# The end of a transformer kernel: its last two feed-forward passes and the output normalisation laid out in programs of their own

**Profiler page.** The page is one execution under the profiler, slowest core; times in us unless marked ns, Lnnn a source line. Parts: engine busy times, 40 slices in busy tenths (PEclk is TensorE's granted clock), DMA queues, the critical chain, the costliest instruction groups (busy, mean ns, idle before and its releaser), DMA issues.

```text
span 1875.1 us, 48824 instructions
## 1 busy us (share of the span) xinstructions
PE 1737.4 (93%) x19865; PEld 997.8 (53%) x19866; DVE 1703.3 (91%) x1775; ACT 1327.6 (71%) x2363; POOL 1203.0 (64%) x892
## 2 busy tenths in 40 slices
PE   8999997688999999999999999999999999999886
PEld 2233322355656565556565655565656556655553
DVE  6788976899999999999999999999999999999954
ACT  0465665577778778777887787778877887778742
POOL 3011114799687767876877787769776787777721
PEclk8699999799999999999999999999999999999899
DMA  5121201000101010110011000110101010001001
GB/s 163 53 60 54 62 27 38 7 10 17 44 16 41 16 27 13 45 43 17 10 27 47 24 31 15 28 44 16 42 17 28 12 48 16 16 9 29 12 12 28
DMA packets 61702, 59.12 MB, mean 32 GB/s; under 512 B 12928, under 2 KB 52096, under 8 KB 61488
## 3 DMA queue, kind: packets, MB, share of 16 engines
q1 hardware_dynamic: 61488, 56.09, 10.5%
HBM read 32.80 MB, written 4.39 MB: 20 GB/s over the span
## 4 chain that ended last, share of the span: by engine, by line
PE 52%; DVE 35%; issue 8%; ACT 3%; DMA 1%; SPq 0%; POOL 0%; DVEq 0%; POOLq 0%; ACTq 0%
PE ps_o L1190 9%; PE ps_g L1134 7%; PE ps_g L1178 7%; DVE rot L1484 6%; DVE ss L1462 6%; PE ps_s L1165 5%; DVE rcos L1470 4%; PE ps_g L1220 4%; DVE ss_max L1440 3%; PE ps_f L1230 3%; PE ps_g L1143 3%; DVE PT L1456 3%; PE ps_s L367 3%; DVE den L1448 3%; PE ps_o L384 3%
## 5 line engine op out<-in xcount | busy, mean ns | idle before, releaser
L1020 POOL TENSOR_TENSOR rsin<-qk,scaled_tab 128x1024 f32<-128x1024 f32 x192 | 455.5, 2394 | 26.0 <-issue 26.0
L1134 PE MATMUL ps_g<-wqk,xs 128*128 128x512 f32 x768 | 404.1, 609 | 10.5 <-ACT qk L1308 5.4
L1190 PE MATMUL ps_o<-zT,M 128*128 128x256 f32 x1536 | 350.6, 382 | 0.0
L1353 ACT COPY zT<-ps_g 128x512 f32<-128x512 f32 x384 | 196.6, 598 | 208.2 <-PE ps_g L1178 208.2
L1190 PEld LDWEIGHTS ps_o<-zT,M 128*128 128x128 f32 x1536 | 291.6, 191 | 72.8 <-issue 35.6
L1143 PEld LDWEIGHTS ps_g<-ident,rot 128*128 128x128 f32 x1536 | 191.2, 142 | 232.1 <-issue 147.4
L1044 POOL TENSOR_TENSOR Pl<-Pl,rden_l 128x1024 f32<-128x1024 f32 x96 | 184.5, 1922 | 167.5 <-DVE rcos L1477 153.3
L1308 ACT COPY qk<-ps_g 128x512 f32<-128x512 f32 x376 | 223.1, 594 | 67.0 <-PE ps_g L1134 55.5
L1143 PE MATMUL ps_g<-ident,rot 128*128 128x128 f32 x1536 | 232.4, 275 | 27.1 <-ACT xnT L1366 24.7
L1470 DVE TENSOR_TENSOR rcos<-qk,scaled_tab 128x2048 f32<-128x2048 f32 x96 | 225.8, 2352 | 10.2 <-DVE rot L1484 0.5
L1477 DVE TENSOR_TENSOR rcos<-rcos,rsin 128x2048 f32<-128x2048 f32 x96 | 221.8, 2310 | 9.9
(11 more groups left out here) (141 smaller groups left out, 2723.4 us busy)
## 6 DMA issues: line engine op xcount, KB each, us to landing
wqk<-in_wqk SPq DMA_DIRECT2D x24, 256.0 KB, 4.4
xs<-xF SPq DMA_DIRECT2D x168, 32.0 KB, 1.9
Q<-q_parts SPq DMA_DIRECT2D x48, 96.0 KB
K<-k_parts SPq DMA_DIRECT2D x48, 96.0 KB
xw<-xw SPq DMA_DIRECT2D x96, 48.0 KB, 1.9
wvT<-in_wvT SPq DMA_DIRECT2D x6, 512.0 KB, 4.3
wo<-in_wo SPq DMA_DIRECT2D x6, 512.0 KB, 5.1
scaled_tab<-in_tab SPq DMA_DIRECT2D x24, 128.0 KB
```

The lines of the kernel that those rows point to most:

```text
L1020: nc.gpsimd.tensor_tensor(r4[:, :, :, e, :], n4[:, :, :, 1 - e, :], sin[:, :, :, e, :].broadcast_to([128, 2, H, DH // 2]), ALU.mult).then_ ...
L1134: nc.tensor.matmul(bank_g("qk", T, j)[:], xs[:, it % 2, W + 128 * t:W + 128 * t + 128], wqk[:, S * j:S * j + S], start=True, stop=True).th ...
L1190: last = nc.tensor.matmul(ps_o[:, 0:256], M[(it // B) % 2][:, h, :], zT[:, h, 256 * half:256 * half + 256], start=h == 0, stop=h == H - 1)
L1353: nc.scalar.copy(zT[:, :, q0:q0 + W], full_g("z", T, w)[:].rearrange("p (h q) -> p h q", h=H)).then_inc(g_free, 1)
```

**Timings so far.**

| | before |
|---|---|
| median of 3 runs | 1878.55 us (1876.88 to 1880.65) |
| profiled execution | 1876.92 us, span 1875.1 us |
| PE busy | 1737.4 us (93%) |
| DVE busy | 1703.3 us (91%) |
| ACT busy | 1327.6 us (71%) |
| POOL busy | 1203.0 us (64%) |
| chain that ended last | PE 52%, DVE 35%, issue 8%, ACT 3% |
| granted clock, 1812 to 1830 us of the span | 0.81 |
| granted clock, 1830 to 1845 and 1845 to 1860 us | 1.00, 1.00 |

**Reference program.**

```python
def reference(x, ...):
    x = _layernorm(x + _L0_attn_ref(x, ...), axis=-1)
    x = _layernorm(x + _L0_ffn_ref(x, ...), axis=-1)
    return x

def _L0_ffn_ref(x, Wqkv, q_scale, k_scale, Wo, ln_g, ln_b, W1, b1, W2, b2):
    for i in range(DEPTH):                                   # DEPTH = 6
        x = attn_layer(shift_tokens(x), Wqkv[i], q_scale[i], k_scale[i], Wo[i]) + x
        x = ffn_layer(shift_tokens(x), ln_g[i], ln_b[i], W1[i], b1[i], W2[i], b2[i]) + x
    return x

def attn_layer(x, Wqkv, qs, ksc, Wo):                        # 16 heads of 64
    q, k, v = split(x @ Wqkv)
    q, k = rotate(l2norm(q) * qs), rotate(l2norm(k) * ksc)   # scaled rotary tables
    out = local_attention(q, k, v)                           # windows of 32, own and earlier one
    return out @ Wo

def ffn_layer(x, g, bln, W1, b1, W2, b2):
    xn = (x - mu) / jnp.sqrt(var + 1e-05) * g + bln
    a, gate = jnp.split(xn @ W1 + b1, 2, -1)                 # 341 columns each
    return a * jax.nn.gelu(gate, approximate=False) @ W2 + b2

def shift_tokens(t):                                         # second half of the features from the token before
    a, s = jnp.split(t, 2, -1)
    s = jnp.pad(s, ((0, 0), (1, 0), (0, 0)))[:, :-1]
    return jnp.concatenate([a, s], -1)
```

**Patch.** The slots end with tile 95. Behind them each engine has a written-out program for the end (`drain`).

- GpSimd multiplies the last tile's P by 1/sum before it works on the norm of pass 22.
- TensorE does the second part of the attention output of the first half of pass 23 ahead of the last tile's z. It does the other half of that output as two products of 128 columns each, one for each tile, ahead of the gates of pass 22; before it was one product of 256 columns behind those gates.
- The shifted copy of x for the last feed-forward pass is made by four ScalarE copies, not by two DMAs.
- The value products of the passes 22 and 23 go into ps_f, ps_o, ps_f in turn, not all into ps_f. The table of Gelu is loaded once.
- The last feed-forward output, its residual, its transposes back, its sum, norm and store are done in two halves of 256 tokens. The sum and norm of batch 2 are ahead of the last hidden products on VectorE.

The diff, cut:

```diff
--- before.py
+++ after.py
@@ -702,26 +702,24 @@
 ALWAYS = 57 * 1024 + 256
 AHEAD = 4
 NG = 4
-SLOTS = range(-AHEAD - 1, NTILE + 2 * NT)
+SLOTS = range(-AHEAD - 1, NTILE)
 
 
 FFN_SLOT = {"ln": 7, "gate": 8, "value": 9, "out": 10}
-FIN_SLOTS = (98, 99, 100, 102)
-NORM_SLOTS = (99, 100, 101, 102)
+LAST, SECOND = NIT - 1, NIT - 2
+FINAL = [(b, range(NT * b, NT * b + NT)) for b in range(B - 1)] + [(B - 1, range(NT * B - NT, NT * B - 2)), (B - 1, range(NT * B - 2, NT * B))]
 
 
 def ffn_at(op, T):
 
     for it in range(max(0, T // NT - 3), min(NIT, T // NT + 1)):
-        if NT * it + FFN_SLOT[op] - (it == NIT - 1) == T:
+        if NT * it + FFN_SLOT[op] == T:
             return it
 
 
 def out_chunks(T):
 
     it, t = divmod(T, NT)
-    if it == NIT and t in (1, 2):
-        return [(NIT - 1, 1, 0), (NIT - 1, 1, 1)] if t == 1 else []
     it, half, part = ((it - 1, 0, 1), (it - 1, 1, 0), (it - 1, 1, 1), (it, 0, 0))[t]
     return [(it, half, part)] if 0 <= it < NIT else []
 
@@ -740,16 +738,13 @@
         table[name] = len(table)
 
     for T in SLOTS:
-        if ffn_at("ln", T) not in (None, NIT - 1):
...
             for k in range(3):
...
                 use(g, "qk", T + AHEAD, j)
@@ -771,6 +766,16 @@
         if 0 <= T - 1 < NTILE - 1:
             for w in range(4):
                 use(g, "z", T - 1, w)
+    for w in range(4):
+        use(g, "z", NTILE - 1, w)
+    use(o, "attn", LAST, 1)
+    for it in (SECOND, LAST):
+        use(g, "xn", it)
+        for k in range(3):
+            use(g, "gate", it, k)
+            use((f, o, f)[k], "hidden", it, k)
+        use(o, "out", it)
+    use(f, "out", LAST)
     return g, o, f
...
+        SLOT_B = range(0, NTILE)
...
@@ -980,11 +986,12 @@
                     for n in ("cols", "w1", "w2"):
                         load(layer, n)
 
-            shift2(NIT - 1)
-            for b in range(B):
-                sp.wait_ge(c_norm, NT * (b + 1))
-                sp.dma_start(out[b].rearrange("(t p) d -> p t d", p=128), y_fin[:, NT * b:NT * b + NT, :]).then_inc(c_out, 16)
-            sp.wait_ge(c_out, 16 * B)
+            for b, tiles in FINAL:
+                first, behind = tiles[0], tiles[-1] + 1
+                sp.wait_ge(c_norm, behind)
+                rows = slice(128 * (first - NT * b), 128 * (behind - NT * b))
+                sp.dma_start(out[b, rows].rearrange("(t p) d -> p t d", p=128), y_fin[:, first:behind, :]).then_inc(c_out, 16)
+            sp.wait_ge(c_out, 16 * len(FINAL))
 
...
             def slot(T):
...
-                if ffn_at("ln", T) is not None:
+                if ffn_at("ln", T) not in (None, SECOND):
                     rstd_of(ffn_at("ln", T))
-                if T in FIN_SLOTS:
...
             part = Kept()
             part.clear, part.first_tables, part.clear_rest, part.slot = clear, first_tables, clear_rest, slot
             dense.gpsimd(pool, part)
             for T in SLOT_B:
                 slot(T)
+            normalise(NTILE - 1)
+            rstd_of(SECOND)
+            last_rstd(0)
+            last_rstd(1)
+            rstd_of(LAST)
+            for i in range(2, len(FINAL)):
+                last_rstd(i)
 
...
             def ffn_in(it):
-                final = it == NIT - 1
-                if final:
+                if it == LAST:
                     pe.wait_ge(sub_done, NTILE)
-                ps = keep.ps_2[:, 1, :] if final else bank_f("ln", it)
-                pe.wait_ge(xs2_moved, 32 * (it + 1))
+                    pe.wait_ge(last_xs2, 4)
+                    ps = keep.ps_2[:, 1, :]
+                else:
+                    ps = bank_f("ln", it)
+                    pe.wait_ge(xs2_moved, 32 * (it + 1))
                 for t in range(NT):
                     last = nc.tensor.transpose(ps[:, 128 * t:128 * t + 128], xs2[:, 128 * t:128 * t + 128], ident[:])
-                last.then_inc(l_full if final else f_full, 1)
+                last.then_inc(l_full if it == LAST else f_full, 1)
...
             def ffn_values(it, k):
                 c0, m = 128 * k, FC[k]
-                nc.tensor.matmul(bank_f("hidden", it, k)[0:m, :], w1[:, c0:c0 + m], xnT[:], start=True, stop=True).then_inc(f_full, 1)
+                if ("hidden", it, k) in fi:
+                    nc.tensor.matmul(bank_f("hidden", it, k)[0:m, :], w1[:, c0:c0 + m], xnT[:], start=True, stop=True).then_inc(f_full, 1)
+                else:
+                    nc.tensor.matmul(bank_o("hidden", it, k)[0:m, :], w1[:, c0:c0 + m], xnT[:], start=True, stop=True).then_inc(o_full, 1)
 
             def ffn_out(it):
-                ps = bank_f("out", it)
                 pe.wait_ge(ld["w2"], 16 * (it // B + 1))
+                ps = bank_o("out", it) if it == SECOND else bank_f("out", it)
+                pe.wait_ge(f_free, fi["hidden", it, 2] + 1)
                 for k, m in enumerate(FC):
                     last = nc.tensor.matmul(ps[:], w2[0:m, k, :], hid[0:m, k, :], start=k == 0, stop=k == len(FC) - 1)
-                last.then_inc(f_full, 1)
...
-            def last_transposes(b):
-                pe.wait_ge(f_free, fi["out", NIT - B + b] + 1)
-                pe.wait_ge(sub_done, NTILE)
-                if b:
-                    pe.wait_ge(c_sum, b)
-                for t in range(NT):
-                    last = nc.tensor.transpose(keep.ps_2[:, 0, 128 * t:128 * t + 128], x[:, b * S + 128 * t:b * S + 128 * t + 128], ident[:])
+                last.then_inc(o_full if it == SECOND else f_full, 1)
+
+            def last_out(half):
+                ps = (bank_o, bank_f)[half]("out", LAST)
+                pe.wait_ge(f_free, fi["hidden", LAST, 2] + 1)
+                for k, m in enumerate(FC):
+                    last = nc.tensor.matmul(ps[:, 0:256], w2[0:m, k, :], hid[0:m, k, 256 * half:256 * half + 256],
+                                            start=k == 0, stop=k == len(FC) - 1)
+                last.then_inc((o_full, f_full)[half], 1)
+
+            def last_attention():
+                for t in (2, 3):
+                    pe.wait_ge(g_free, gi["z", NT * LAST + t, 3] + 1)
+                    if t == 2:
+                        bank_o("attn", LAST, 1)
+                    for h in range(H):
+                        last = nc.tensor.matmul(ps_o[:, 128 * (t - 2):128 * (t - 2) + 128], M[(LAST // B) % 2][:, h, :],
+                                                zT[:, h, 128 * t:128 * t + 128], start=h == 0, stop=h == H - 1)
+                last.then_inc(o_full, 1)
+
+            def last_transposes(i):
+                b, tiles = FINAL[i]
+                if i < 2:
+                    pe.wait_ge(f_free, fi["out", NIT - B + b] + 1)
+                elif i == 2:
+                    pe.wait_ge(o_free, oi["out", SECOND] + 1)
+                else:
+                    pe.wait_ge((o_free, f_free)[i - 3], (oi, fi)[i - 3]["out", LAST] + 1)
+                if i == 0:
+                    pe.wait_ge(sub_done, NTILE)
+                elif i < 4:
+                    pe.wait_ge(c_sum, i)
+                else:
+                    pe.wait_ge(l_free, 1)
+                for t in tiles:
+                    c = 128 * (t - tiles[0])
+                    last = nc.tensor.transpose(keep.ps_2[:, i // 4, c:c + 128], x[:, 128 * t:128 * t + 128], ident[:])
                 last.then_inc(c_full, 1)
...
-                if T == NTILE:
-                    weigh_inputs(T - 1)
-                if T >= NTILE:
-                    for chunk in out_chunks(T):
-                        attention_out(*chunk)
-                if T == FIN_SLOTS[1]:
-                    last_transposes(1)
...
-                if T < NTILE:
-                    for chunk in out_chunks(T):
-                        attention_out(*chunk)
+                for chunk in out_chunks(T):
...
-                if is_tile(T - 1) and T < NTILE:
+                if is_tile(T - 1):
                     weigh_inputs(T - 1)
-                if T in FIN_SLOTS and T != FIN_SLOTS[1]:
-                    last_transposes(FIN_SLOTS.index(T))
+
+            def drain():
+                attention_out(LAST, 0, 1)
+                weigh_inputs(NTILE - 1)
+                last_transposes(0)
+                ffn_norm(SECOND)
+                last_attention()
+                last_transposes(1)
+                for k in range(3):
+                    ffn_gate(SECOND, k)
+                ffn_in(LAST)
+                for k in range(3):
+                    ffn_values(SECOND, k)
+                ffn_out(SECOND)
+                ffn_norm(LAST)
+                last_transposes(2)
+                for k in range(3):
+                    ffn_gate(LAST, k)
+                for k in range(3):
+                    ffn_values(LAST, k)
+                for half in range(2):
+                    last_out(half)
+                for half in range(2):
+                    last_transposes(3 + half)
 
             part = Kept()
             part.first_values, part.project_qk, part.slot = first_values, project_qk, slot
```

(132 more changed lines are left out.)

**Estimate beforehand.** Only the last 60 us change, where one chain of short steps sets the end. Terms 0.6 + 0.8 + 3.4 + 2.7 = 7.5 us less (z's 2.8 us inside the 0.6) give 1871.0 us, range 1865.5 to 1875.5.

**After the run.** The kernel now needs 0.52% less time.

The changed kernel takes 1867.51 us (median of 22 runs, 1859.90 to 1881.70), the kernel before 1876.95 us (median of 22, 1872.46 to 1883.61). The medians differ by 9.4 us. The ratio is 0.9948, with a 95% interval of 0.9934 to 0.9962, which by itself is about 9.8 us less, between 7 and 12.

What follows compares the result with a forecast made beforehand.

Steps and rivals of the forecast that it cites:

- The last tile: Last tile's z: with P first and 3.7 us of attention output in the gap, ends near 1823.6 us, 2.8 us less.
- The 64 short passes: Last half's attention output: weight loads of 0.19 us outlast 128 columns, so about 12.4 us, not 7.07: 5.3 us given back.
- If the loads hide behind the short columns: Alternative for the last half's attention output in 64 passes: the end comes 4 to 5 us earlier; no chance given.
- Attention output ahead of the gates: TensorE before pass 22's values: moved attention output fills waits, so it is through with this and the gates 0.6 us earlier.
- Two banks for values and an earlier norm: Passes 22 and 23: alternating values skip 0.84 us waits, last norm ready before TensorE wants it; 0.8 and 3.4 us less.
- The end in halves: From pass 23's last hidden product to the end: 10.2 us in halves instead of 12.9, 2.7 us less.
- The way to a slower time: TensorE falls to 1.2 GHz during the 64 short passes, taking twice as long; end near 1880 us; slower 0.03.

**Why the prediction was right, and which of its steps was wrong.**

The forecast was 1871.0 us, 7.5 us less than before, within 1865.5 to 1875.5. Measured were 1867.5 us and a ratio of 0.9948 (0.9934 to 0.9962). In part that is luck. The stretch that the change acts on became 13.1 us shorter in the profiles, which from the forecast's own starting point of 1878.55 us gives 1865.5 us, the very edge of the range. The time fell well inside because the timed runs show only 9.4 us of those 13.1, and why that is so stays open (last paragraph of this section).

**The main cause, outright.** The stretch from the last tile's score maximum to the end (the tail) is a chain of steps that wait for each other, and it became 13 us shorter: 63.5 and 63.9 us in two executions of the kernel before, 50.4 to 50.5 us in four of the changed one. No single part carries it. The last tile's z ends 2.9 us sooner, the hidden products of pass 22 another 3.8 us, those of pass 23 another 3.3 us, and the end another 3.1 us. The largest step, in pass 22, is that the attention output of the first half (4.31 us) no longer stands behind z but fills the gap ahead of it. About 2.4 of the 13 us are TensorE's clock, which before was at 1.2 GHz for the last z (3.80 us, not 2.00) and for part of the output behind it (4.31 us, not 3.72; 4.70 us in the second execution, which makes it 2.8); the rest is waits and steps that are gone from the chain. The Trainium skill, "Advanced Engine Details and Errata", in the footnote of the section on clock domains, says that the array's clock is gated to 1.2 GHz when idle; the trace agrees, with 4.73 us of idle TensorE ahead of that z in both executions of the kernel before.

**The last tile: right.** Forecast: z 2.8 us sooner, since GpSimd takes P first and attention output fills the gap. It came 2.9 us sooner, 1.1 us by an earlier start and 1.8 us by the clock. Undone one at a time in the changed kernel, the order on GpSimd is worth 1.1 us and the output moved ahead 1.9 us; in neither case did z lose its clock. Both undone together was not tried.

**The 64 short passes: wrong, and this is the failed step.** The forecast said that each weight load of 0.19 us "outlasts the columns", so that cutting the attention output of the last half from 32 passes of 256 columns into 64 of 128 would take 12.4 us and give 5.3 us back. They took 7.31 us against 7.07 us: 0.24 us back. The load's record does last 0.19 us, but a load began every 0.113 us. The length of one record had been taken for the pace. The Trainium skill, "TensorE: Matmul & The Clock Gate", section "LDWEIGHTS (loading the stationary operand)", gives columns / 1.2 ns for a load, which is 107 ns for 128 columns. The 113 ns from load to load here leave room for that, but don't measure it: half of the 0.221 us of a pass with 256 columns is 111 ns, so the columns alone may set the pace. The forecast had named this case ("If the loads hide behind the short columns, the end comes 4 to 5 us earlier instead"), and it is what came. Put 7.3 us for 12.4 us into the forecast's sum and 7.5 becomes 12.6 us, near the 13.1 us of the tails, though two of its other terms are off by about 1 us each, in opposite directions, as the next two paragraphs show.

**Attention output ahead of the gates: under-rated.** The forecast only let it fill a wait, and had TensorE through with gates and outputs of that stage 0.6 us sooner, which is 5.7 us with 7.3 us for the short passes. It was through 6.8 us sooner. With the second half's output put back behind the gates, the hidden products of pass 22 end 3.55 us later: TensorE waits 1.61 us for the scaled inputs, and the residual and shifted copy for the last pass are no longer hidden behind the gates (another wait of 1.03 us).

**Two banks for values and an earlier norm: right in sum for pass 23, not seen in pass 22.** Forecast were 0.8 us for pass 22 and 3.4 us for pass 23. From the residual of pass 22 to the last hidden product of pass 23 it is 3.3 us less. Of these, 2.2 us are not the banks but the norm: the gates of pass 23 begin 0.58 us behind the residual, not 2.74 us. The other 1.2 us lie between the first value product and the last hidden one (4.54 against 5.71 us). In pass 22, the stretch from the end of TensorE's work ahead of the values to the last hidden product became 0.1 us longer (5.66 against 5.56 us), since the statistics of pass 23 and batch 1's norm now stand ahead of the hidden products on VectorE: the first of these begins 2.72 us behind the first value product, not 1.06. In pass 23, batch 2's norm does the same (1.87 us, not 1.06). The banks still count in both: with all values in one bank the waits cost 3.9 us at full clock, about 2.0 us in each pass. So in pass 22 the earlier norms take back what the banks give, and the gates of pass 23, which begin 2.2 us sooner, return it. None of these moves on VectorE was undone alone.

**The end in halves: right, a little more.** Forecast 2.7 us, measured 3.1 us from the last hidden product to the end. With the last batch in one piece, about 1.9 us come back at full clock: 1.4 us of compute and 0.5 us of store. The other 1.2 us I put down to the norms of the batches 1 and 2, which before held VectorE when the last output was ready (the last residual began 1.4 us behind it); in their new places they hold up hidden products instead, as said above.

**The way to a slower time: it didn't come, but its mechanism is real.** The fear was that TensorE falls to 1.2 GHz in the short passes. It stayed at 1.00 through them. (Twice 12.4 us would also have put the end near 1883, not the 1880 us of the forecast.) Yet each of three kernels that undid a part behind z lost clock in the tail: with the output behind the gates 2.6 us, with values in one bank 5.3 us, with the last batch in one piece 3.2 us. In that last kernel half of it (1.55 us) fell on code that was not edited and behind the same work as in the changed kernel, where it didn't fall in four executions; so the clock in these stretches also differs from execution to execution.

**What stays open.** The medians differ by 9.4 us, the tails by 13.1 us and more. All four profiled executions of the changed kernel (1859.9 to 1863.4 us) are quicker than its median, while of the two of the kernel before one is at its median (1876.9 us) and one above it (1884.2 us). In all profiles the tail began between 1805.9 and 1818.5 us, in the same code ahead of it, with falls of the clock there that came in one execution and not in another. So the time ahead of the tail spreads as widely as the effect. Whether the slower of the timed executions were late before the tail or lost clock in it can't be told, since they left no profile. Two parts were not undone alone. The Gelu table is one. The other is ScalarE's copies in place of two DMAs: before, these were issued at 1842.29 and 1842.81 us and took 2.2 and 2.3 us to land, while TensorE came to use them at 1846.40, so it didn't wait for them there; what they would cost in the new order, where TensorE wants the copy 2.4 us behind the residual, is not known.

**What to carry to other kernels.**

Read the pace of TensorE, whose records overlap, from the starts of the records (count by span), not from the length of one. In a drain where nothing is left to overlap, order each engine's program by what the others wait for: work that needs nothing new goes into the gap of the longest handoff, and what a later step waits for goes ahead of work that can wait. This has a price: here the statistics and norms that went ahead on VectorE held up the first hidden product by 1.7 us in one pass and by 0.8 us in the next, so count what stands behind the moved work as well. A wait taken out there may be worth more than itself, since a TensorE that was idle for half of a stretch may also lose its clock (it did after 3.86 us of work in 7.8 us); compare such kernels by a stretch that begins at an event that both share.

**What the runs showed of the hardware.**

- float32 passes with 128 columns and a new weight tile each ran at 0.114 us a pass (7.31 / 64), with 256 columns at 0.221 us (7.07 / 32). Cutting the columns cost 3%.
- A wait of TensorE does not decide the clock alone. After 2.21 us of idle it stayed at 2.4 GHz, after 4.73 us it fell; and after 7.8 us with 3.86 us of work, in which no single wait was over 2.1 us, it fell as well (the output product took 5.46 us, not 2.82). It differs between executions too: behind the same work that product took 2.82 us in four executions of the changed kernel and 4.37 us in the one with the last batch in one piece.
- Storing 128 KB in place of 256 KB shortened the time from the last norm to the end by 0.5 us only (2.21 against 2.74 us); from issue to landing the stores took 1.8 and 2.3 us.
